# Windowed attention inside a macaron block: value projection into block-diagonal form with head-masked weights

## Chip, cores and metric

The kernel runs on one core of a Trainium2 chip. The metric is the device time of one execution in microseconds (us), lower is better. The engines of a core work side by side, each through its own list of instructions in order, and wait for one another on semaphores: PE (TensorE, matmuls; its weight loads are shown as PEld), DVE (VectorE), ACT (ScalarE), POOL (GpSimd) and SP, which starts DMAs. PE reads SBUF and writes PSUM, a memory of eight banks of 128 partitions by 512 f32.

## The reference

A "macaron" block on `x` of shape (16, 256, 128), in f32: half a mixture-of-experts feed-forward, windowed attention, the other half of the feed-forward.

```python
x = x + 0.5 * moe(layernorm(x))         # 8 experts, two per token, hidden 512
x = x + attention(layernorm(x))         # 16 heads of 8
x = x + 0.5 * moe(layernorm(x))         # the same weights again
# attention
q, k, v = (x @ W.T, split into 16 heads of 8, for W in Wq, Wk, Wv)
scores  = q k^T / sqrt(8), kept where |i - j| <= 16, in row 0 and in column 0
out     = (softmax(scores) v, heads joined) @ Wo.T
```

## The kernel before

**Stages.** The program first routes all tokens to experts (to some 122 us), works through 39 tiles of 256 token rows of the first feed-forward (to some 270 us), then runs the attention stage (270 to about 680 us), in which the routing of the second feed-forward is interleaved, and then the 39 tiles of the second feed-forward.

**The attention stage** is a software pipeline over the 16 batches (sequences of 256 tokens). `batches` calls `attention_step(i, ...)` on each engine for i from −2 to 17; the middle ones run in a hardware loop of two steps a turn. In step i an engine projects batch i+1 (`project`), does scores and softmax of batch i (`middle`), finishes batch i−1 (`finish`), and routes batch i−2 for the second feed-forward (`route`). There is no scheduler: each engine goes through the order written in its own `attention_step`, and only semaphores tie them.

**Heads.** The 16 heads are 4 groups (`g`) of 4 heads (`h`). The sequence is cut in 8 blocks of 32 queries; a block of queries sees two blocks of 32 keys out of 9 (the sequence is padded by 16 on either side: `aT`, 128 x 288, is the normalised input, transposed and padded). Probabilities of one block and one group stand as 128 rows, 4 heads by 32 keys. So that one matmul can weigh the values of four heads, the values must stand in block-diagonal form: `vbd[32 h + key, block, g, h', 0:8]` holds the value of head h' where h' = h, and zero elsewhere; a ninth column of ones gives the sum of the probabilities.

**How `vbd` is filled.** POOL copies `aT` into `aTr`, in which each block of 32 tokens stands four times side by side (L508). With such a block as the stationary operand PE computes, for each of the 9 blocks, a 128 x 128 product in which rows 32 h to 32 h + 31 hold the values of the 32 tokens for h = 0 to 3, with all heads in the columns (L1347). ACT then copies, from each of the four row strips, only the columns of its own head into `vbd` (`values`, L706): 4 copies for each of 3 PSUM banks. `vbd` is zeroed once at the start (L458), so the other cells stay zero.

**Order of the projections.** PE's `project_slots` goes through nine outputs ("slots") of half a bank to a bank: 1 and 2 are queries, 3 to 6 keys, 7 to 9 values. They share banks 4, 5 and 0 to 3, so value slot 7 waits until DVE has read query slot 1 (`slot_free`, `qk_done`, L1207), slot 8 for slot 2 and slot 9 for slot 3. Slot 9 also holds plain values of the whole batch (L1353, L1355), which ACT copies to `vp` (L712). Around them PE does, in order: transpose of the normalised input (L1222), queries (L1338), keys (L1341), router logits (L1371), values (L1347 to L1355), transpose of the finished attention (L1245), scores of token 0 (L1255), positions within experts (`route_p`, L1382 to L1387), output projection (L1267), scores of the next batch (L1279, L1286), and the weighing of values (L1304, L1311, L1319, L1326).

DVE's order in a step: add the expert results, layernorm statistics (L251 to L275), row maxima `mx` (L893), subtraction (L899), transpose of the probabilities (L938), `qrow` and `krow` (L916), choice of experts (`choose`, L978 to L993), `g_neg`, the maximum of token 0's scores (L947, waits for L1255), `assign` (L1010 to L1028, waits for L1387), residual (L957). POOL's order: normalisation (L582, L587), merging of the attention with token 0 (L544 to L562), `aTr` (L508), `mxd` (L517), `k0` and `q0` (L524, L526), and the scatter of routed rows (L601), which waits for the tags that DVE and ACT write (L743).

All f32 matmuls appear in the trace as two records each, called passes below.

Of the kernel before, what the change touches and what calls it, by code (L numbers as in the profile page):

```python
# [5 lines left out]
ALU = mybir.AluOpType  # L6
# [7 lines left out]
P = 128  # L14
# [6 lines left out]
def macaron_kernel(nc, x, Wq, Wk, Wv, Wo, Wr, br, W1, b1, W2, b2, out):  # L21
    B, S, D = x.shape
# [13 lines left out]
    HD, NH, WIN = 8, 16, 16  # L36
    HP, HG = 4, 4
    QB = 32
    NQ = S // QB
# [9 lines left out]
    SLOTS = 9  # L49
# [3 lines left out]
    with ExitStack() as ctx:  # L53
        def sb(name, shape, dt=F32):
            return ctx.enter_context(nc.sbuf_tensor(name, shape, dt))

        def sem(name):
            return ctx.enter_context(nc.semaphore(name))
# [74 lines left out]
        z = banks[0:4]  # L133
# [6 lines left out]
        wnat = sb("wnat", [P, 4, D])  # L140
        wqr, wkr = sb("wqr", [P, HG, P]), sb("wkr", [P, HG, P])
        wvT, woT = sb("wvT", [P, D]), sb("woT", [P, D])

        identb = sb("identb", [P, P], BF16)
        maskb = sb("maskb", [P, NQ, 2 * QB], BF16)
# [8 lines left out]

        axn = sb("axn", [P, 2, D])
        aT = sb("aT", [P, PADS])
        aTr = sb("aTr", [P, NQ + 1, HP, QB])
        hi_q, hi_k = sb("hi_q", [P, 2, 2 * S], F16), sb("hi_k", [P, HG, PADS], F16)
        qrow = sb("qrow", [P, 2, HG, S], F16)
        krow = sb("krow", [P, 2, HG, PADS], F16)  # L160
# [68 lines left out]
        o_full, mg_chain, dd_done, ee_done, mden_done, mrec_done, att_done = (  # L229
            sem(n) for n in ("o_full", "mg_chain", "dd_done", "ee_done", "mden_done", "mrec_done", "att_done"))  # L230
        atT_full, atT_done, wo_full, res_done = (sem(n) for n in ("atT_full", "atT_done", "wo_full", "res_done"))
        aTr_done = sem("aTr_done")

        signs_chain, lack_done, ob_done, beside_done = (
            sem(n) for n in ("signs_chain", "lack_done", "ob_done", "beside_done"))
# [5 lines left out]
        PLACE_LINKS = 9  # L241
        TABLE_LINKS = 24 + TURN - 2
        N_WEIGHT_LOADS = 7
        N_CONSTS = 10
        b1t_done = sem("b1t_done")
        taken_reset = sem("taken_reset")
        b1_full, b1_done = sem("b1_full"), sem("b1_done")
# [172 lines left out]
        def _(pool):  # L420
# [7 lines left out]
            for a, v in ((ones16, 1.0), (before, 1.0), (tri_e, 1.0), (no_token, 0.0)):  # L428
# [15 lines left out]
                           allow_small_or_imprecise_dtypes=True).then_inc(const_done, 1)  # L444
            nc.gpsimd.iota(tile_no[:, :], [[1, TILES]], base=0, channel_multiplier=0,
                           allow_small_or_imprecise_dtypes=True).then_inc(const_done, 1)
            n = [0]

            def settle(ins):
# [44 lines left out]
            def attention_step(i, odd, fetch, project, middle, finish, route):  # L494

                if project or route:
                    norms(i, par(i, odd), project, route)
                if finish:
                    pool.wait_ge(ob_done, i)
                    nc.gpsimd.tensor_tensor(ahead[:, :], o_sb[:, S0_AT:S0_AT + NM], o_sb[:, MT_AT:MT_AT + NM],  # L500
                                            ALU.subtract).then_inc(dd_done, 1)
                    merge(i - 1, 1 - par(i, odd))
                if project:

                    pool.wait_ge(aT_done, i + 2)
                    if middle:
                        pool.wait_ge(pj_full, SLOTS * (i + 1))
                    nc.gpsimd.tensor_tensor(  # L508
                        aTr[:, :, :, :],
                        aT[:, :].rearrange("p (q k) -> p q k", k=QB)[:, :, None, :].broadcast_to([P, NQ + 1, HP, QB]),  # L510
                        ones[:, :, None, None].broadcast_to([P, NQ + 1, HP, QB]), ALU.mult).then_inc(aTr_done, 1)
                if middle:

                    pool.wait_ge(mx_done, i + 1)
                    if finish:
                        pool.wait_ge(o_full, i)
                    nc.gpsimd.tensor_tensor(  # L517
                        mxd[:, :, :, :],
                        mx[:, :, :].rearrange("p g q -> p q g")[:, :, :, None].broadcast_to([P, NQ, HG, HP]),
                        strip[:, None, None, :].broadcast_to([P, NQ, HG, HP]), ALU.mult).then_inc(mxd_done, 1)  # L520
                if project:
                    u = 1 - par(i, odd)
                    pool.wait_ge(qk_done, 6 * (i + 1) + 6)
                    nc.gpsimd.tensor_tensor(k0[:, u, :, :], krow[:, u, :, WIN:WIN + 1].broadcast_to([P, HG, HP]),  # L524
                                            strip[:, None, :].broadcast_to([P, HG, HP]), ALU.mult).then_inc(bd_done, 1)
                    nc.gpsimd.tensor_tensor(q0[:, u, :, :], qrow[:, u, :, 0:1].broadcast_to([P, HG, NH]),  # L526
                                            strip16[:, :, :], ALU.mult).then_inc(bd_done, 1)
                if route:
                    scatter(1, i - 2, par(i, odd))
# [99 lines left out]
        def _(act):  # L629
# [5 lines left out]
            def turn_weights():  # L635
                act.wait_ge(b1_full, 1)
                nc.scalar.copy(b1T[:, :], gT[1][:, 0:E * HC]).then_inc(b1_done, 1)

                act.wait_ge(wT_full, 1)
                for k, w in enumerate((wqr, wkr)):  # L640
                    nc.scalar.activation(
                        w[:, :, :].rearrange("p g (h r d) -> p (g h) r d", h=HP, d=HD),
                        z[0][:, k * D:(k + 1) * D].rearrange("p (h d) -> p h d", d=HD)[:, :, None, :]
                        .broadcast_to([P, NH, 4, HD]),
                        ACT.Copy, scale=HD ** -0.5 if k == 0 else 1.0).then_inc(wT_done, 1)
                nc.scalar.copy(wvT[:, :], z[0][:, 2 * D:3 * D]).then_inc(wT_done, 1)
                nc.scalar.copy(woT[:, :], z[0][:, 3 * D:4 * D]).then_inc(wT_done, 1)

            def attention_step(i, odd, fetch, project, middle, finish, route):
# [49 lines left out]
            def values(b, u, finish):  # L699

                for k in range(7, 10):
                    act.wait_ge(pj_full, SLOTS * b + k)
                    first, m = 4 * (k - 7), (4 if k < 9 else 1)
                    for j in range(HP):
                        sj = slice(QB * j, QB * (j + 1))
                        last = nc.scalar.copy(  # L706
                            vbd[sj, u, first:first + m, :, j, 0:HD].rearrange("p q g d -> p (q g) d"),
                            slots[k][sj, 0:m * D].rearrange("p (n h d) -> p n h d", h=HP, d=HD)[:, :, j, :])
                    last.then_inc(vb_done, 1)
                if finish:  # L710
                    act.wait_ge(att_done, b - 1)
                nc.scalar.copy(vp[:, u, :, :], slots[9][:, D:4 * D].rearrange("p (t d) -> p t d", t=3)  # L712
                               ).then_inc(vp_done, 1)
                if finish:
                    turned_output(b - 1)
# [468 lines left out]
        def _(pe):  # L1184
            def turn_weights():

                pe.wait_ge(weights_loaded, 16 * N_WEIGHT_LOADS)
                nc.tensor.transpose(gT[1][:, 0:E * HC], b1n[:, :], ident[0:E * HC, 0:E * HC]).then_inc(b1_full, 1)
                pe.wait_ge(b1_done, 1)
                for k in range(4):  # L1190
                    last = nc.tensor.transpose(z[0][:, k * D:(k + 1) * D], wnat[:, k, :], ident[:, :])
                last.then_inc(wT_full, 1)
                pe.wait_ge(wT_done, 4)

            def slot_free(b, k, middle, route):

# [133 lines left out]
            def project_slots(b, which, middle, route):  # L1330

                pe.wait_ge(aT_done, b + 1)
                for k in which:
                    slot_free(b, k, middle, route)
                    o = slots[k]
                    if k < 3:
                        for n in range(2):
                            last = nc.tensor.matmul(o[:, n * S:(n + 1) * S], wqr[:, 2 * k - 2 + n, :],  # L1338
                                                    aT[:, WIN:WIN + S], start=True, stop=True)
                    elif k < 7:  # L1340
                        last = nc.tensor.matmul(o[:, 0:PADS], wkr[:, k - 3, :], aT[:, :], start=True, stop=True)  # L1341
                    else:
                        if k == 7:
                            pe.wait_ge(aTr_done, b + 1)
                        for n in range(4 if k < 9 else 1):
                            q = 4 * (k - 7) + n
                            last = nc.tensor.matmul(  # L1347
                                o[:, n * D:(n + 1) * D],
                                aTr[:, q, :, :].rearrange("p h k -> p (h k)"), wvT[:, :],
                                start=True, stop=True)  # L1350
                        if k == 9:
                            for t in range(NT_B):
                                nc.tensor.matmul(o[:, (t + 1) * D:(t + 2) * D], aT[:, WIN + t * P:WIN + (t + 1) * P],  # L1353
                                                 wvT[:, :], start=True, stop=True)
                            last = nc.tensor.matmul(o[:, 3 * D:4 * D], aT[:, WIN:WIN + 1].broadcast_to([P, P]),  # L1355
                                                    wvT[:, :], start=True, stop=True)
                    last.then_inc(pj_full, 1)
# [142 lines left out]
```

## Time and profile before

| | |
|---|---|
| times of three runs | 867.51, 869.04, 870.63 us; median 869.04 |
| profiled execution, from first to last instruction | 865.1 us |
| mean granted TensorE clock | 0.924 of full speed |
| PE / PE weight loads / DVE busy | 595.7 / 481.9 / 655.8 us (69, 56, 76% of the span) |
| ACT / POOL busy | 359.4 / 490.8 us (42, 57%) |
| copy `aTr`, POOL, L508 | 16 instructions, 33.7 us |
| value products, PE, L1347 | 288 passes |
| evictions into `vbd`, ACT, L706 | 192 instructions, 45.4 us |

The profiled execution has no time of its own beside its span; the span runs from the first to the last instruction of the program, and the median of the runs lies 3.9 us above it. Busy time of an engine is the time in which one of its instructions was running; matmuls are pipelined, so their times overlap and a group's busy time is not the sum of them. A time in brackets such as `[0.51 <-PE psum L1255]` says how long the engine had been idle and what ended the wait. TensorE's clock has two levels here, 2.4 GHz (granted 1.00) and 1.2 GHz (0.50).

### The profile page before, as it was taken

The page shows a single profiled execution, that of the slowest core. Times are in us where ns is not written, and L with a number is a line of the kernel's source. Part 1 is how long each engine was busy: PE and PEld are TensorE (multiplying, and loading weights), DVE is VectorE, ACT ScalarE, POOL GpSimd, SP SyncE. Part 2 cuts the span into 40 slices and gives each one's busy share as a digit, 9 for nine tenths or more (in the row PEclk, how much of TensorE's full clock was granted, in tenths as well). Part 3 has the DMA queues.
Part 4 walks back from the last instruction along what each step waited for, and adds up shares of the span by engine and source line. Part 5 has one row for each costly group of instructions (what it writes and reads, how often), then busy time and mean ns, then how long its engine had stood idle before and what let it go on. Part 6 is the DMA issues. An engine that isn't in the chain of part 4 may idle for free.

```text
span 865.1 us, 27122 instructions
## 1 busy us (share of the span) xinstructions
PE 595.7 (69%) x8869; PEld 481.9 (56%) x8886; DVE 655.8 (76%) x2130; ACT 359.4 (42%) x1084; POOL 490.8 (57%) x724
## 2 busy tenths in 40 slices
PE   0533019999992778787787878787752299999920
PEld 0422017778782566676666666666641178787810
DVE  6665638888884687888888888888965388888843
ACT  0211405555560455544444445555520155565500
POOL 7477754777774333555555555555553057777730
PEclk9999999999997899999899999999975599999965
DMA  9111232222222000000000000000000422222237
GB/s 283 50 50 52 72 71 63 73 76 73 73 71 62 13 14 15 27 27 26 24 24 24 24 24 24 24 14 15 14 14 16 84 67 73 73 73 78 67 117 198
DMA packets 63434, 49.06 MB, mean 57 GB/s; under 512 B 7602, under 2 KB 56786, under 8 KB 63380
## 3 DMA queue, kind: packets, MB, share of 16 engines
q1 hardware_dynamic: 52116, 28.53, 12.9%
q0 software_dynamic: 9088, 18.76, 6.5%
q10 hardware_dynamic: 2176, 1.07, 0.8%
q8 instruction: 32, 0.52, 0.3%
q14 instruction: 22, 0.18, 0.1%
HBM read 25.36 MB, written 22.97 MB: 56 GB/s over the span
## 4 chain that ended last, share of the span: by engine, by line
PE 33%; POOL 28%; issue 14%; DVE 9%; ACT 8%; DMA 5%; SPq 1%; POOLq 1%; ACTq 0%; DVEq 0%
POOL dispatch_rows L601 13%; PE psum L1434 5%; ACT vbd L706 4%; PE psum L1415 4%; POOL aTr L508 3%; PE psum L1416 3%; PE psum L1417 3%; PE psum L1435 3%; PE psum L1436 3%; POOL result_rows L614 3%; PE psum L1347 3%; PE psum L1426 2%; PE psum L1404 2%; DMA xn<-result_rows 1%; POOL att L554 1%
## 5 line engine op out<-in xcount | busy, mean ns | idle before, releaser
L614 POOL DMA_INDIRECT result_rows<-ysb,y_row x156 | 181.9, 1166 | 57.0 <-issue 57.0
L601 POOL DMA_INDIRECT dispatch_rows<-xn,slot_i x128 | 133.1, 1040 | 40.9 <-issue 40.9
L770 ACT ACTIVATE r<-psum,b_t 128x256 f32<-128x256 f32 x312 | 122.4, 475 | 26.3 <-PE psum L1417 23.0
L1434 PE MATMUL psum<-w2h,rh 128*128 x624 | 115.0, 222 | 0.6 <-DVE rl L1115 0.4
L1436 PE MATMUL psum<-w2h,rl 128*128 x624 | 113.6, 219 | 0.0
L1435 PE MATMUL psum<-w2l,rh 128*128 x624 | 113.6, 219 | 0.0
L593 POOL TENSOR_TENSOR carrier<-ones 128x1 f32<-128x1 f32 x102 | 21.2, 208 | 155.5 <-ACT xn L743 101.0
L1115 DVE TENSOR_TENSOR rl<-r,rh 128x512 f16<-128x512 f32 x156 | 100.5, 685 | 0.0
L1111 DVE CAST rh<-r 128x512 f16<-128x512 f32 x156 | 66.4, 427 | 38.8 <-ACT r L770 36.0
L1415 PE MATMUL psum<-gh,w1h 128*128 128x256 f16 x312 | 86.8, 278 | 1.4 <-DVE gl L1106 0.7
L1416 PE MATMUL psum<-gl,w1h 128*128 128x256 f16 x312 | 86.6, 278 | 0.0
L1417 PE MATMUL psum<-gh,w1l 128*128 128x256 f16 x312 | 86.5, 277 | 0.0
L758 ACT COPY meta<-xg 128x4 f32 (+1 forms) x78 | 15.1, 194 | 130.4 <-PE psum L1404 130.4
L1404 PE MATMUL psum<-ident,xg 128*128 128x128 f32 x156 | 32.4, 291 | 51.3 <-DMA xg<-dispatch_rows 51.2
L1434 PEld LDWEIGHTS psum<-w2h,rh 128*128 128x128 f16 x624 | 60.7, 97 | 11.9 <-issue 1.0
L1319 PE MATMUL psum<-vbd,probT 128*32 128x36 f32 x2048 | 60.0, 201 | 2.1 <-issue 2.1
L1435 PEld LDWEIGHTS psum<-w2l,rh 128*128 128x128 f16 x624 | 61.1, 98 | 0.1
L706 ACT COPY vbd<-psum 32x128 f32<-32x128 f32 (+1 forms) x192 | 45.4, 237 | 37.7 <-PE psum L1347 34.1
L1436 PEld LDWEIGHTS psum<-w2h,rl 128*128 128x128 f16 x624 | 61.0, 98 | 0.0
L1319 PEld LDWEIGHTS psum<-vbd,probT 128*32 128x32 f32 x2048 | 58.1, 114 | 2.6 <-issue 2.6
L1347 PE MATMUL psum<-wvT,aTr 128*128 128x128 f32 x288 | 39.0, 294 | 19.4 <-POOL aTr L508 18.6
L1106 DVE TENSOR_TENSOR gl<-psum,gh 128x256 f16<-128x256 f32 x78 | 32.4, 415 | 22.0 <-ACT gh L759 22.0
(225 smaller groups left out, 1515.9 us busy)
## 6 DMA issues: line engine op xcount, KB each, us to landing
xg<-dispatch_rows SPq DMA_DIRECT2D x78, 130.0 KB
yg<-result_rows SPq DMA_DIRECT2D x32, 128.0 KB
xn<-result_rows SPq DMA_DIRECT2D x32, 128.0 KB, 2.9
result_rows<-ysb,y_row POOLq DMA_INDIRECT x156
xres<-in_L_attn_x_dram SPq DMA_DIRECT2D x4, 512.0 KB, 6.1
w1f<-in_L_ffn_W_dram SPq DMA_DIRECT2D x1, 2048.0 KB, 9.4
dispatch_rows<-xn,slot_i POOLq DMA_INDIRECT x128
out_dram<-xres SPq DMA_DIRECT2D x4, 512.0 KB, 3.5
```

The costliest lines, as they stand in the source:

```text
L601: pool.indirect_dma_start(xs, bass.IndirectOffsetOnAxis(ap=slot_i[:, u, k, t:t + 1], axis=0), xn[:, place_of(ffn, m, u, t), k, :], None).t ...
L614: pool.indirect_dma_start(ys, bass.IndirectOffsetOnAxis(ap=y_row[:, u, h:h + 1], axis=0), ysb[:, u, h, :], None).then_inc(stored[u], 16)
L706: last = nc.scalar.copy(vbd[sj, u, first:first + m, :, j, 0:HD].rearrange("p q g d -> p (q g) d"), slots[k][sj, 0:m * D].rearrange("p (n h ...
L770: ins = nc.scalar.activation(r[:, u, j, :], hidden, ACT.Relu, bias=b1_t[:, bass.ds(t, 1), j], scale=1.0 / WSCALE)
L1115: nc.vector.tensor_tensor(rl[:, u, 2 * h:2 * h + 2, :], r[:, u, 2 * h:2 * h + 2, :], rh[:, u, 2 * h:2 * h + 2, :], ALU.subtract).then_inc( ...
L1319: last = nc.tensor.matmul(ob[QB * j:QB * (j + 1), at:at + HP * (HD + 1)], probT[:, g * NQ + q, part, :], vbd[:, u, q + part, g, :, :].rear ...
L1415: nc.tensor.matmul(o, wh, gh[:, u, :], start=True, stop=False)
L1416: nc.tensor.matmul(o, wh, gl[:, u, :], start=False, stop=False)
L1417: last = nc.tensor.matmul(o, wl, gh[:, u, :], start=False, stop=True)
L1434: nc.tensor.matmul(o, rh[:, u, j, a], wh, start=False, stop=False)
L1435: nc.tensor.matmul(o, rh[:, u, j, a], wl, start=False, stop=False)
L1436: last = nc.tensor.matmul(o, rl[:, u, j, a], wh, start=False, stop=(j == HC - 1))
```

## The change

The weights are masked instead of the evictions. `wv_head[:, h, :]` is the transposed value weight with all columns zero but those of heads h of each group (4 masks, 128 x 512 f32). It is zeroed by POOL with the other constants and filled by ACT once, with four strided copies out of PSUM. For each block of 32 tokens, PE multiplies the 128 x 32 block of `aT` itself (stationary) with each of the four masked weights, and puts the four products on the four row strips of the PSUM bank, that is on four column groups of the array: 36 matmuls of 32 output rows instead of 9 of 128. The bank then holds block-diagonal values with zeros, and ACT copies it with one instruction over all 128 partitions. POOL's copy `aTr` and the waits tied to it go.

```diff
+        wv_head = sb("wv_head", [P, HP, D])
-        aTr = sb("aTr", [P, NQ + 1, HP, QB])
-        aTr_done = sem("aTr_done")
-        N_CONSTS = 10
+        N_CONSTS = 11
...
+            nc.gpsimd.memset(wv_head[:, :, :], 0.0).then_inc(const_done, 1)
...
-                if project:
-
-                    pool.wait_ge(aT_done, i + 2)
-                    if middle:
-                        pool.wait_ge(pj_full, SLOTS * (i + 1))
-                    nc.gpsimd.tensor_tensor(
-                        aTr[:, :, :, :],
-                        aT[:, :].rearrange("p (q k) -> p q k", k=QB)[:, :, None, :].broadcast_to([P, NQ + 1, HP, QB]),
-                        ones[:, :, None, None].broadcast_to([P, NQ + 1, HP, QB]), ALU.mult).then_inc(aTr_done, 1)
...
                 nc.scalar.copy(wvT[:, :], z[0][:, 2 * D:3 * D]).then_inc(wT_done, 1)
+                for h in range(HP):
+                    last = nc.scalar.copy(
+                        wv_head[:, h, :].rearrange("p (g h d) -> p g h d", g=HG, h=HP)[:, :, h, :],
+                        z[0][:, 2 * D:3 * D].rearrange("p (g h d) -> p g h d", g=HG, h=HP)[:, :, h, :])
+                last.then_inc(wT_done, 1)
...
-                    for j in range(HP):
-                        sj = slice(QB * j, QB * (j + 1))
-                        last = nc.scalar.copy(
-                            vbd[sj, u, first:first + m, :, j, 0:HD].rearrange("p q g d -> p (q g) d"),
-                            slots[k][sj, 0:m * D].rearrange("p (n h d) -> p n h d", h=HP, d=HD)[:, :, j, :])
-                    last.then_inc(vb_done, 1)
+                    nc.scalar.copy(
+                        vbd[:, u, first:first + m, :, :, 0:HD].rearrange("p q g h d -> p (q g h) d"),
+                        slots[k][:, 0:m * D].rearrange("p (n d) -> p n d", d=HD)).then_inc(vb_done, 1)
...
-                pe.wait_ge(wT_done, 4)
+                pe.wait_ge(wT_done, 5)
...
-                        if k == 7:
-                            pe.wait_ge(aTr_done, b + 1)
                         for n in range(4 if k < 9 else 1):
                             q = 4 * (k - 7) + n
-                            last = nc.tensor.matmul(
-                                o[:, n * D:(n + 1) * D],
-                                aTr[:, q, :, :].rearrange("p h k -> p (h k)"), wvT[:, :],
-                                start=True, stop=True)
+                            for h in range(HP):
+                                last = nc.tensor.matmul(o[QB * h:QB * (h + 1), n * D:(n + 1) * D],
+                                                        aT[:, QB * q:QB * (q + 1)], wv_head[:, h, :],
+                                                        start=True, stop=True)
```

## Rows read from the trace of the kernel before

**Rows 1.** POOL's waits, 290 to 625 us: total us, times, longest us

```profile
POOL carrier L593 <- ACT xn L743: 76.5, 13, 7.3
```

**Rows 2.** DVE's waits, 290 to 625 us

```profile
DVE g_neg L947 <- PE psum L1255: 16.7, 15, 5.1
```

**Rows 3.** One step in order of time: start us, us, engine, line, what, count [idle]

```profile
500.92 1.35 DVE L916 SCALAR_TENSOR_TENSOR qrow<-hi_q,neg_q,psum 128x512 f16<-128x512 f16 x2
...
501.17 2.11 POOL L508 TENSOR_TENSOR aTr<-aT,ones 128x1152 f32<-128x1152 f32 x1
501.28 0.51 PE L1371 MATMUL psum<-wr,xT 128*128 128x8 f32 x4
...
503.42 2.25 PE L1347 MATMUL psum<-wvT,aTr 128*128 128x128 f32 x18 [1.64 <-POOL aTr L508]
...
504.59 2.99 ACT L706 COPY vbd<-psum 32x128 f32<-32x128 f32 x12 [2.45 <-PE psum L1347]
...
506.75 0.17 DVE L993 TENSOR_TENSOR both<-one 128x16 f16 x1
...
507.33 0.20 PE L1382 MATMUL psum<-both,before 128*128 128x8 f16 x2
...
507.44 0.41 DVE L947 TENSOR_REDUCE g_neg<-psum 16x1 f32<-16x256 f32 x1 [0.51 <-PE psum L1255]
...
507.78 0.15 DVE L1010 TENSOR_TENSOR place<-psum,taken 128x16 f32<-128x16 f32 x1
```

**Rows 4.** The step before it, in order of time

```profile
481.02 2.25 PE L1347 MATMUL psum<-wvT,aTr 128*128 128x128 f32 x18 [0.27 <-POOL aTr L508]
...
485.04 0.41 DVE L947 TENSOR_REDUCE g_neg<-psum 16x1 f32<-16x256 f32 x1 [0.48 <-PE psum L1255]
```

**Rows 5.** Two products with 32 output rows, in order of time

```profile
490.28 0.27 PE L1311 MATMUL psum<-mxd,fold 128*32 128x32 f32 x8
...
490.37 3.51 PE L1319 MATMUL psum<-vbd,probT 128*32 128x36 f32 x125
```

**Rows 6.** Groups by line, attention stage: count, busy us, mean ns, idle us

```profile
L1311 PE MATMUL psum<-mxd,fold 128*32 128x32 f32 x112 | 3.8, 207 | 0.0
...
L706 ACT COPY vbd<-psum 32x128 f32<-32x128 f32 x128 | 34.0, 266 | 35.6 <-PE psum L1347 34.1
...
L675 ACT CAST hi_q<-psum 128x512 f16<-128x512 f32 x32 | 17.4, 578 | 6.5 <-PE psum L1338 6.5
```

**Rows 7.** Steps −1 and 0 in order of time

```profile
288.62 2.17 PE L1347 MATMUL psum<-wvT,aTr 128*128 128x128 f32 x18
...
292.73 0.48 ACT L712 COPY vp<-psum 128x384 f32<-128x384 f32 x1
...
308.07 0.46 ACT L687 ACTIVATE g_exp<-psum,g_neg 16x256 f32<-16x256 f32 x1
```

**Rows 8.** Setup and first tile in order of time

```profile
6.24 0.51 POOL L463 MEMSET maskb<- 128x512 bf16 x1
...
18.82 1.09 PE L1363 MATMUL psum<-ident,xn 128*128 128x128 f32 x4 [18.82 <-DVE xn L848]
...
126.02 0.19 ACT L758 COPY meta<-xg 128x4 f32<-128x4 f32 x1 [21.34 <-PE psum L1404]
```

**Rows 9.** Step 1's value products, and `g_neg` of two later steps

```profile
323.17 3.06 PE L1347 MATMUL psum<-wvT,aTr 128*128 128x128 f32 x18 [2.78 <-POOL aTr L508]
...
373.27 0.41 DVE L947 TENSOR_REDUCE g_neg<-psum 16x1 f32<-16x256 f32 x1 [2.15 <-PE psum L1255]
...
418.96 0.41 DVE L947 TENSOR_REDUCE g_neg<-psum 16x1 f32<-16x256 f32 x1 [1.98 <-PE psum L1255]
```

**Rows 10.** Windows: us, busy PE PEld DVE ACT POOL, clock, DMA, GB/s

```profile
365.36:368.77 3.41, 1.77 (x16) 1.66 (x15) 3.32 (x9) 0.98 (x4) 2.95 (x5) 1.00 0.01 2
368.77:372.19 3.42, 3.42 (x18) 3.29 (x17) 1.80 (x11) 2.24 (x9) 0.00 (x0) 0.50 0.02 5
...
474.59:478.00 3.41, 3.41 (x8) 2.75 (x9) 3.41 (x6) 2.86 (x6) 2.18 (x6) 0.50 0.00 0
```

## The prediction, made before the change was run

> **What bounds the kernel now.** I read the page first (busy shares, the 40 slices, the chain that ended last), then the waits of each engine over the attention stage, then one step of its loop in order of time, then the granted clock by windows. The page's chain runs through POOL's copy `aTr`, the value matmuls of L1347 and the evictions of L706, which is exactly what the change touches, and it invites the conclusion that all of that time is to be had. The waits say otherwise. POOL stands 76.5 us waiting for the row tags [rows 1], so 2.1 us less on POOL is no gain by itself. DVE hardly waits for anybody: over the stage from 290 to 625 us its one large wait is 16.7 us in 15 pieces at `g_neg`, for L1255 on PE [rows 2]. DVE goes through its step of some 22 us in order with almost no other gap, so DVE sets the step, and what the change can return is this wait, plus what the first steps lose elsewhere. Ahead of L1255 on PE stands the value group, and it waits for `aTr`.
>
> The reader should see this in one step [rows 3]. PE is done with L1371 at 501.79 and could begin L1347, whose bank is free when the first half of the `qrow` pair is done at about 501.6; it begins at 503.42, 1.64 us of that waiting for `aTr`. L1347 to L1255 are issued in order, and `g_neg` starts 4.02 us after L1347. DVE finished L993 at 506.92 and stood 0.51 us. In a step in which PE's clock was at its lower level shortly before (granted 0.50 of 2.4 GHz until 478.0, [rows 10]) L1371 is late itself, and L1347 waits for `aTr` only 0.27 us, with nearly the same wait, 0.48, at `g_neg` [rows 4].
>
> **The change part by part.** *The copy.* 16 POOL instructions of 2.11 us go, with their two waits. POOL comes to `mxd` and to the wait for `krow` earlier and then stands longer for the tags; worth nothing on POOL. On PE the start of L1347 moves to 501.75, 1.67 us earlier, in an undisturbed step [rows 3], and by at most 0.27 us in one like [rows 4].
>
> *The matmuls.* Nine of 128 columns become 36 of 32 output rows each, four on four column groups. Each f32 matmul shows as two passes (18 records for 9), and 18 passes take 2.25 us, 0.125 each [rows 3]. The new group has 72 passes of the same 128 moving columns. If four groups run side by side, it takes 18 × 0.125 = 2.25 us, as now. The nearest row is the `fold` product L1311, also f32, 128 rows on 32 columns, four matmuls on four column groups: its 8 passes fill 0.27 us, first start to last end, and one lasts 0.207 of it, so they start within some 0.07 us; L1319, which stays on one column group for 16 passes, needs 3.51/125 = 0.028 us a pass [rows 5, 6]. 7 × 0.028 would be 0.20, so the four groups overlap, at 36% or better. At 36% the new group takes 72 × 0.125 × 0.36 = 3.2 us; that is the upper end, 2.25 the lower. I take 2.5, since passes of 0.125 us hide the launching of their neighbours better than passes of 0.028: 0.25 more than now. Without overlap it would be 9.0 us, and these rows speak against it.
>
> The Trainium skill has a rule that speaks against the change: "TensorE: Matmul & The Clock Gate", Part 3, The mechanism, says that matmuls keep strict program order and that only weight loads are pulled ahead. Were the two passes of each matmul issued in that order, only the second of one and the first of the next would overlap; the eight passes of L1311 within 0.07 us don't look like it [rows 5]. The same page's table of measured packings gives 2.38 times for three column tiles, by which the group would take some 3.8 us at most (an estimate); no run here shows that figure.
>
> *What this gives an undisturbed step.* `g_neg` could start at 501.75 + 4.02 + 0.25 = 506.0, before L993 ends (506.92), so its wait goes, at 3.2 us too (506.7). Late next is L1010, which needs the products of L1382 and its followers: now L1382 starts at 507.33, behind L1255, and L1010 at 507.78, 0.45 later. With L1255 out of the way L1382 starts some 0.06 after L993, so L1010 comes at about 507.4: 0.4 us of gain, not 0.51. After that DVE runs as now.
>
> *The evictions.* Twelve ACT copies of 32 partitions, 3.0 us together [rows 3], become three over 128 partitions. ACT's time goes by elements of a partition: 128 take 0.266, and 512 from PSUM take 0.578 in `hi_q` [rows 6]. So 2 × 0.58 + 0.27 = 1.43 us, 1.57 less. In the steady loop that lies off DVE's path, but it is needed there: with the old evictions `vp` and the output's L1267 would come right behind the new `g_neg`. In the first two steps it is on the path. In step −1 the evictions and `vp` (292.73 + 0.48 = 293.2) hold the scores [rows 7]. There L1347 starts at 288.62, behind PE's own work, so no copy is saved; the last value bank is ready 2.5 us, six more passes (0.7) and some 0.2 of their end later, at 292.0, then 0.27 and 0.48: 292.75, 0.45 earlier. In step 0 `g_exp` starts at 308.07 behind `vp` again [rows 7], and moves by about as much. Together 0.9 (0 to 1.5).
>
> *Setup.* One memset of 128x512 f32 on POOL (0.51 for as many bf16 elements) ends long before PE's first work at 18.8. Four ACT copies of 128x32, at most 0.27 each [rows 6], 1.1 us, stand ahead of ACT's weight casts; ACT then waits 21.3 us for the first tile, which comes behind POOL's scatter [rows 8]. PE's wait for the weights takes in one copy more, and all engines' wait for the constants one memset more, under the same cover. All this costs nothing; without that cover 0.5 and 1.1.
>
> **The sum.** Of the 16.7 us at `g_neg`:
> - Step 1 has 5.1 [rows 2]. There L1347 waits 2.78 for `aTr` and then takes 3.06 us instead of 2.25, the clock falling within it [rows 9]. Its start moves by 1.67 as above, the 0.8 likely go with it, 0.25 come on top: 2.2 (1.4 to 3.1, with the matmuls behind it).
> - Two steps have 2.15 and 1.98 [rows 9]. In the first, the stretch ahead had PE busy 1.77 of 3.41 us, with L1347's wait for `aTr` in it, and then the granted clock was 0.50, so 1.2 GHz, through L1347 to L1245 [rows 10]. Without that idle time the clock likely stays; 1.6 each, 3.2 (0.8, the undisturbed gain, to 4.1).
> - The other twelve hold 16.7 − 5.1 − 4.1 = 7.5; step 0's is counted above. Of eleven, six as in [rows 3] give 0.4 each, five as in [rows 4] nothing, since 0.27 of earlier start meets 0.25 of longer group: 2.4 (0 to 4.4).
>
> 2.2 + 3.2 + 2.4 + 0.9 = 8.7 us. The profiled span of 865.1 becomes 856.4. The median of the three runs is 869.0, 3.9 above the span; with the same 3.9, 860.3. By the ends: 2.2 to 13.1 us, 855.9 to 866.8.
>
> **The rivals.**
> *The passes overlap only in pairs* (slower). The group takes 36 × 0.125 + 0.125 = 4.6 us, 2.35 more than now. An undisturbed step has its `g_neg` 2.35 − 1.67 = 0.7 later, a disturbed one 2.1 later: 6 × 0.7 + 5 × 2.1 = 14.7, and the first three steps lose about 3.5: some 18 us, 887. It decides from a group of 3.9 us (2.5 plus the slack of 0.9 and the wait of 0.5). Against it stands L1311; for it that L1311's passes are short, and that no row shows four f32 streams of 128 columns at once. Chance 0.10. This is what the Trainium skill's order of issue ("TensorE: Matmul & The Clock Gate", Part 3) would do here.
> *No overlap.* 9.0 us, 5.1 later in each of 15 steps: 76 us, 945. 0.03.
> *The clock takes it back.* PE ends its step earlier and idles longer before L1222, so more steps look like [rows 4]. For it: already now a stretch with PE half idle is followed by the lower level [rows 10]. Against: there DVE's wait was no longer than elsewhere [rows 4], so nothing is lost. The steady 2.4 and half of the 3.2 go; 4 us remain or less: 865. 0.10.
> *The path was never here*: POOL's scatters set the step, and DVE's wait only absorbs slack; then nothing changes, 869. Against: scatters start from DVE's tags, so they move with them. 0.04.
>
> **How the numbers follow.** The forecast holds 0.73, at 855.9 to 866.8. The likeliest is 860.3. With the clock's case the range goes to 868, and leaves out the slower rivals (0.13) and part of the last one. A change below 0.3%, 2.6 us, can't be told from none: faster takes the forecast (0.72) and most of the clock's case (0.07); same the rest of these and the last rival, 0.08; slower 0.13.
>
> **What would show it.** Right: no `aTr` on POOL; L1347's group in 2.2 to 3.2 us, beginning right behind L1371; L706 three per step at about 0.58, 0.58, 0.27; DVE's wait at `g_neg` from 16.7 to under 8 us; an undisturbed step 0.4 shorter. Wrong: the group above 3.9 us, a new wait of DVE at L1010 or L957 as large as the old one, or steps as long as now with the wait gone.

## The result and the profile after

The changed kernel takes 859.29 us (median of 4 runs, 857.48 to 860.50), the kernel before 868.27 beside it (866.73 to 870.63). The medians lie 9.0 us apart; the ratio of the runs is 0.9885, 95% interval 0.9854 to 0.9916, that is 1.15% or 10.0 us. Forecast were 860.3 us and, for the span, 856.4; the profiled span is 855.6. The forecast held. One of its terms did not, and the study is mostly about that one. One execution of a kernel below, the evictions alone, took 2973.86 us beside 860 to 867 for its other eleven and is left out of the figures.

Line numbers move with the diff: values L1339 (before L1347), plain values L1344 and L1346, evictions L700 (L706), `g_neg` L940 (L947), scores of token 0 L1248 (L1255), `mx` L886 (L893).

One step of the changed kernel in order of time, the lines that answer to [rows 3]:

```profile
448.73 0.51 PE L1362 MATMUL psum<-wr,xT 128*128 128x8 f32 x4
...
449.17 2.17 PE L1339 MATMUL psum<-wv_head,aT 128*32 128x128 f32 x72
450.32 0.59 ACT L700 COPY vbd<-psum 128x512 f32<-128x512 f32 x1 [0.99 <-PE psum L1339]
...
452.24 0.27 ACT L700 COPY vbd<-psum 128x128 f32<-128x128 f32 x1 [0.47 <-PE psum L1346]
...
453.44 0.17 DVE L986 TENSOR_TENSOR both<-one 128x16 f16 x1
453.53 0.41 DVE L940 TENSOR_REDUCE g_neg<-psum 16x1 f32<-16x256 f32 x1
453.67 0.20 PE L1373 MATMUL psum<-both,before 128*128 128x8 f16 x2 [0.41 <-DVE both L986]
...
453.99 0.17 DVE L1003 TENSOR_TENSOR place<-psum,taken 128x16 f32<-128x16 f32 x1
```

The value group begins right behind L1362, with no wait. Its 72 passes fill 2.17 us where 18 filled 2.25 [rows 3]: four products on four column groups cost what one wide product cost. `g_neg` has no bracket any more, it follows `both` at once, and now PE waits for `both`. Two views of one group show how far the passes overlap; here the same group cut off after 35 and after 255 ns:

```profile
449.17 0.32 PE L1339 MATMUL psum<-wv_head,aT 128*32 128x128 f32 x4
449.17 0.52 PE L1339 MATMUL psum<-wv_head,aT 128*32 128x128 f32 x10
```

Four passes have begun within 35 ns. The groups of ACT by line and form over the stage (count, busy us, mean ns, idle us) show the evictions:

```profile
L700 ACT COPY vbd<-psum 128x512 f32<-128x512 f32 x32 | 18.8, 587 | 19.6 <-PE psum L1339 19.6
...
L700 ACT COPY vbd<-psum 128x128 f32<-128x128 f32 x16 | 4.2, 265 | 7.5 <-PE psum L1346 7.5
```

So 2 × 0.587 + 0.265 = 1.44 us a step for some 3.0, and 128 elements of 128 partitions take what 128 of 32 took [rows 6]. The waits over 285 to 620 us (total us, times, longest us):

```profile
POOL carrier L584 <- ACT xn L736: 67.2, 13, 5.6
...
PE psum L1215 <- POOL axn L578: 31.0, 13, 2.9
...
DVE g_neg L940 <- PE psum L1248: 5.9, 8, 2.0
...
DVE krow L909 <- ACT hi_k L678: 1.4, 4, 0.4
```

DVE's wait at `g_neg` went from 16.7 us [rows 2] to 5.9. New is a small wait at `krow`, and PE waits 31.0 us for `axn`, for which the kernel before waited 19.0 (the same view of it):

```profile
PE psum L1222 <- POOL axn L587: 19.0, 14, 2.1
```

**Where the time came from.** The first instruction of DVE's step is `mx`. Its starts, from the timelines of both kernels:

| `mx` of batch | before | after | gained since the line above |
|---|---|---|---|
| 0 | 295.67 | 294.63 | 1.04 |
| 1 | 313.32 | 311.84 | 0.44 |
| 2 | 335.70 | 331.38 | 2.84 |
| 3 | 357.77 | 352.48 | 0.97 |
| 4 | 381.17 | 373.79 | 2.09 |
| 5 | 403.62 | 395.87 | 0.37 |
| 6 | 426.85 | 417.19 | 1.91 |
| 15 | 623.06 | 612.67 | 0.73, in nine steps |

10.4 us are gained at the end of the stage, and 0.9 of these are lost behind it (the spans differ by 9.5). The table's point is its last line: of 10.4 us, 9.7 are there by the `mx` of batch 6, and the nine steps of the running pipeline give almost nothing, though their waits at `g_neg` are mostly gone. Before, two of these steps took 44.31 us (22.40 + 21.91); after, 44.38, unequally shared:

```profile
417.19 2.36 DVE L886 TENSOR_REDUCE mx<-psum 128x16 f32<-128x1024 f32 x2
...
440.25 2.36 DVE L886 TENSOR_REDUCE mx<-psum 128x16 f32<-128x1024 f32 x2 [0.21 <-DVE rstd L274]
...
461.58 2.35 DVE L886 TENSOR_REDUCE mx<-psum 128x16 f32<-128x1024 f32 x2
```

These are steps of 23.06 and 21.33. Windows of the changed kernel over that pair (us, busy time of PE, PEld, DVE, ACT, POOL, granted clock, DMA) say what the long one has:

```profile
439.50:442.90 3.40, 0.48 (x3) 0.20 (x2) 3.08 (x6) 0.32 (x2) 3.21 (x7) 1.00 0.06 20
442.90:446.30 3.40, 3.05 (x7) 2.52 (x8) 3.40 (x5) 3.12 (x7) 1.42 (x6) 0.50 0.00 0
446.30:463.40 17.10, 14.32 (x393) 11.94 (x392) 15.11 (x63) 6.79 (x21) 7.87 (x15) 1.00 0.10 31
463.40:470.20 6.80, 5.61 (x14) 4.14 (x15) 6.66 (x9) 4.38 (x10) 4.55 (x11) 0.50 0.00 0
```

PE is granted 0.50 of full speed (1.2 GHz) for 3.4 us in the short step and for 6.8 in the long one; the kernel before had one stretch of 3.4 us in a pair ([rows 10], the next ones at 519.0 and 563.3). In order of time, the long step shows what that costs:

```profile
464.13 0.66 PE L1215 MATMUL psum<-ident,axn 128*128 128x128 f32 x2 [2.92 <-POOL axn L578]
...
469.25 2.58 PE L1334 MATMUL psum<-aT,wkr 128*128 128x288 f32 x8
470.84 1.97 DVE L909 SCALAR_TENSOR_TENSOR krow<-hi_k,neg_k,psum 128x288 f16<-128x288 f16 x4 [0.35 <-ACT hi_k L678]
...
472.10 2.17 PE L1339 MATMUL psum<-wv_head,aT 128*32 128x128 f32 x72
...
476.23 0.41 DVE L940 TENSOR_REDUCE g_neg<-psum 16x1 f32<-16x256 f32 x1 [0.45 <-PE psum L1248]
```

PE stands 2.92 us before the transposes of L1215 (at most 2.1 before the change), then does queries and keys at the low clock and comes to the value group 10.52 us behind its step's `mx`; in the short step it is 8.92 (449.17 − 440.25). The start that the copy's removal gave is eaten by late keys: `krow` waits, and `g_neg` again. This reading is what the runs below put to the test.

Not all of the 1.7 us between the two steps is the clock's. Before the change the steps of a pair differed by 0.49 us too, yet `place` came 14.21 us behind `mx` in both, with the low stretch (485.38 − 471.17) and without it (507.78 − 493.57, [rows 3]): the 0.49 lies in DVE's own instructions and gaps behind the residual. After the change `place` comes 15.00 us behind `mx` in the long step and 13.74 in the short one (453.99 − 440.25), so about 1.26 us go to the low clock and the rest to the old difference. The lines of the kernel before, then the long step's `place`:

```profile
471.17 2.36 DVE L893 TENSOR_REDUCE mx<-psum 128x16 f32<-128x1024 f32 x2
...
485.38 0.15 DVE L1010 TENSOR_TENSOR place<-psum,taken 128x16 f32<-128x16 f32 x1
...
493.57 2.36 DVE L893 TENSOR_REDUCE mx<-psum 128x16 f32<-128x1024 f32 x2 [0.21 <-DVE rstd L275]
```

```profile
476.58 0.15 DVE L1003 TENSOR_TENSOR place<-psum,taken 128x16 f32<-128x16 f32 x1
```

### The profile page after: what moved, and what is told of

Its sections match the earlier page's. It is cut to its first block, busy times and chain, and to the rows that moved or that the text cites. A ratio compares the mean times of both kernels' runs of the same rounds, so it can differ in the third digit from the quotient of the medians.

```text
span 855.6 us, 28686 instructions
## 1 busy us (share of the span) xinstructions
PE 599.4 (70%) x9749; PEld 482.7 (56%) x9750; DVE 656.3 (77%) x2130; ACT 339.7 (40%) x944; POOL 457.0 (53%) x709
## 4 chain that ended last, share of the span: by engine, by line
PE 41%; POOL 19%; DVE 17%; issue 12%; DMA 6%; ACT 3%; SPq 1%; ACTq 0%; DVEq 0%; POOLq 0%
POOL dispatch_rows L592 12%; PE psum L1425 5%; PE psum L1331 5%; PE psum L1406 4%; PE psum L1407 3%; PE psum L1408 3%; PE psum L1426 3%; PE psum L1427 3%; POOL result_rows L605 3%; PE psum L1339 2%; PE psum L1417 2%; PE psum L1395 2%; PE psum L1334 2%; DMA result_rows<-ysb,y_row 2%; DMA xn<-result_rows 2%
## 5 line engine op out<-in xcount | busy, mean ns | idle before, releaser
L1331 PE MATMUL psum<-aT,wqr 128*128 128x256 f32 x128 | 48.9, 548 | 7.4 <-ACT aT L655 7.4
L1395 PEld LDWEIGHTS psum<-ident,xg 128*128 128x128 f32 x156 | 16.6, 146 | 54.4 <-DMA xg<-dispatch_rows 51.9
```

## The experiments

**1. The copy alone, and the evictions alone.** The first kernel is the one before without `aTr`: 36 products on four column groups with the unmasked weights, the twelve evictions as they were. The second is the changed one with POOL's copy put back and PE waiting for it.

```diff
# copy alone, from the kernel before (aTr and its semaphore gone)
-                            last = nc.tensor.matmul(o[:, n * D:(n + 1) * D],
-                                aTr[:, q, :, :].rearrange("p h k -> p (h k)"), wvT[:, :], ...)
+                            for h in range(HP):
+                                last = nc.tensor.matmul(o[QB * h:QB * (h + 1), n * D:(n + 1) * D],
+                                                        aT[:, QB * q:QB * (q + 1)], wvT[:, :], ...)
# evictions alone, from the changed kernel
+                    nc.gpsimd.tensor_tensor(aTr[:, :, :, :], ...).then_inc(aTr_done, 1)   # POOL
+                        if k == 7:
+                            pe.wait_ge(aTr_done, b + 1)
```

> The kernel before without POOL's copy: PE takes the 36 matmuls of 32 output rows, but on the unmasked weights, and ACT keeps its twelve evictions. Theory: the gain comes from the earlier start of the value group on PE. Then only what the evictions gave in steps -1 and 0 is missing (1.0 + 0.5 us in the traces of before and after): about 861 us, 1.5 above the changed kernel. Rival, that the evictions made the gain: at least two thirds of it missing, 866 or more.

> The changed kernel with POOL's copy kept, and with PE's wait for it: masked weights and three evictions, but the value group starts as late as before. The copy is written to a buffer that is idle in this stage and read by nobody. Theory: about 1.5 us faster than before, 867. Rival, that the evictions made the gain: 860 to 862.

Measured: copy alone 857.88 us against 866.85 (ratio 0.9905, 0.9879 to 0.9931), evictions alone 862.66 (0.9954, 0.9938 to 0.9970). So 8.2 us from the copy and 4.0 from the evictions, where both together gave 10.0; the three intervals leave room for a plain sum. That the evictions made the gain is ruled out. With the copy alone the median is 1.4 us below the changed kernel's instead of 1.5 above, while by the ratios to the kernel before beside each it is 0.2% slower: the runs can't tell a difference of this size. Three starts of `mx` with the copy alone:

```profile
378.48 2.35 DVE L882 TENSOR_REDUCE mx<-psum 128x16 f32<-128x1024 f32 x2
...
400.32 2.36 DVE L882 TENSOR_REDUCE mx<-psum 128x16 f32<-128x1024 f32 x2 [0.21 <-DVE rstd L273]
421.64 2.36 DVE L882 TENSOR_REDUCE mx<-psum 128x16 f32<-128x1024 f32 x2
```

Here a pair takes 43.16 us, 1.15 less than before: that is the steady gain undisturbed, 0.58 a step, and while it lasted the low stretches were of 3.4 us. From 509.9 on this kernel has stretches of 6.8 us as well, and a pair takes 44.32. `place` in three steps, the first with a low stretch of 3.4 us, the second with none, the third with one of 6.8:

```profile
435.39 0.17 DVE L999 TENSOR_TENSOR place<-psum,taken 128x16 f32<-128x16 f32 x1
...
443.47 2.36 DVE L882 TENSOR_REDUCE mx<-psum 128x16 f32<-128x1024 f32 x2 [0.21 <-DVE rstd L273]
...
457.21 0.17 DVE L999 TENSOR_TENSOR place<-psum,taken 128x16 f32<-128x16 f32 x1
...
508.18 2.35 DVE L882 TENSOR_REDUCE mx<-psum 128x16 f32<-128x1024 f32 x2
...
523.12 0.15 DVE L999 TENSOR_TENSOR place<-psum,taken 128x16 f32<-128x16 f32 x1
```

That is 13.75, 13.74 and 14.94 us behind `mx` (421.64, 443.47, 508.18). Without the copy, too, a stretch of 3.4 us costs next to nothing (0.26 at most, in the step from 464.80), and one of 6.8 costs 1.2. With the evictions alone the steady steps stay as before (21.90 and 22.39), and `g_neg` waits nearly as long in total:

```profile
DVE g_neg L952 <- PE psum L1260: 15.5, 15, 3.7
```

Of its 4.0 us I had expected 1.5. The start gives most of that in its trace (`mx` of batch 0 comes 0.74 earlier, step 0 takes 0.50 less); steps 1 and 3 (21.31 for 22.38, 21.90 for 23.40) and step 5 (21.88 for 23.23) give 3.9 more, and step 13 loses 1.4 (22.91 for 21.49), where a low stretch fell on the value group. In the early steps the low stretches lie at 357.9, 381.8 and 402.3, no longer on it. So steps 3 and 5 became 1.50 and 1.35 us shorter with PE waiting for the copy as before. That the place of these stretches can make the early steps cheaper was not in the prediction.

**2. Does the place of the low stretches carry the gain?** The kernel before with DVE given more to do ahead of the stage, which shifts everything behind it.

```diff
+                if isinstance(i, int) and i == -2:
+                    nc.vector.memset(prob[:, 0:16, :], 0.0)
+                    nc.vector.memset(prob[:, 16:32, :], 0.0)
```

> The kernel before, with two spare memsets on DVE ahead of the attention stage that begin it some 1 to 2 us later; nothing else. Theory: of the gain, some 3 to 4 us come from two steps (and part of step 1) in which PE's lower clock happened to fall on the value group of the kernel before, so a mere shift can move these falls away, as the run with the evictions alone seems to do: 0 to 3 us faster than before in spite of the added work. Rival, that these falls belong to the kernel and come back after any shift: 1 to 2 us slower.

Measured 867.37 against 866.83 (1.0000, 0.9989 to 1.0012), between theory and rival: no gain and no loss. The profiled execution was the fastest of the twelve, 864.37 us. In it step 1 waits 3.5 us for `g_neg` instead of 5.1, while step 2 has the longer wait, 2.4, that steps 3 and 5 had, and the total is 13.5 us instead of 16.7. So the hits (steps in which a low stretch falls on the value group) can move and get fewer by a mere shift, and in one execution place alone was worth some 3 us of waits, not 10; over all executions the shift gave nothing. How the hits fall in the executions that were not profiled, no run shows.

**3. What does the wait for the copy cost, and what POOL's time?** The changed kernel with POOL's copy back, and nobody waiting for it (the same lines as above without `pe.wait_ge`).

> The changed kernel with POOL's copy kept, 2.1 us in each step, but with no one waiting for it (it goes to an idle buffer and is read by nobody). Theory: POOL's time is worth nothing, only PE's wait was; 859, within 2 us of the changed kernel. Rival, that POOL's load itself is on the path, by way of mxd, k0, q0 or the scatter: at least half of what the run with the evictions alone lost to the changed kernel comes back, 861 or more.

Measured 858.78 us (0.9906, 0.9886 to 0.9926), the changed kernel's time. The 2.11 us of POOL are worth nothing; what the copy cost was PE's wait. The evictions-alone kernel differs from this one by that wait only, and is some 4 us slower (0.9954 against 0.9906, and the intervals do not touch).

**4. Is it the column groups?** The same 36 products with the heads in the outer loop, so that up to four products, eight passes, in a row stay on one column group.

```diff
-                        for n in range(4 if k < 9 else 1):
-                            q = 4 * (k - 7) + n
-                            for h in range(HP):
+                        for h in range(HP):
+                            for n in range(4 if k < 9 else 1):
+                                q = 4 * (k - 7) + n
```

> The changed kernel with the loop over heads outside the loop over blocks, so that up to eight passes in a row stay on one column group; the same 36 matmuls. Theory: the 2.17 us of the group hang on four column groups side by side. With passes of 0.112 us one after the other, and some overlap where the column group changes, the group takes 5.4 to 8.1 us, 3.2 to 5.9 more; DVE's wait at g_neg grows by that in nearly every step, and the time by 40 to 75 us, to 900 to 935. Rival, that PE has slack here or that the order does not matter: the group under 3 us and the time within 1% of the changed kernel.

Measured, one run: 892.09 us. The group in order of time, and DVE's wait:

```profile
373.52 4.55 PE L1339 MATMUL psum<-wv_head,aT 128*32 128x128 f32 x72
```

```profile
DVE g_neg L940 <- PE psum L1248: 37.7, 14, 4.3
```

Twice the time for the same products, though less than the 5.4 to 8.1 us and 900 to 935 expected: two neighbouring heads still overlap. The first pass of the second head starts at 373.987, 6 ns behind the fifth pass of the first head and before its last three (374.090, 374.199, 374.308). The order of the loop over heads is what makes the change pay: with this one it costs 25 us against the kernel before. The time of the prediction's rival with overlap in pairs (4.6 us, 887) fits this kernel, and not the changed one.

**5. Can PE be kept at the high clock?** Two tries to fill its idle time with spare products, 32 behind the weighing, or 12 just ahead of the transposes of L1215.

```diff
# first
+                    for _ in range(32):
+                        nc.tensor.matmul(gb[:, 416:512], ones16[:, :], before[:, 0:96], start=True, stop=True)
# second
+                    pe.wait_ge(centred, i + 2)
+                    for _ in range(12):
+                        nc.tensor.matmul(gb[:, 416:512], ones16[:, :], before[:, 0:96], start=True, stop=True)
```

> The changed kernel with 32 spare f16 matmuls (128 x 128 by 96 columns, into unused PSUM columns) behind the weighing of the values, where PE now idles 2.8 to 2.9 us before the transpose of the next input; about 1.8 us at the full clock. Theory: the steady loop gained nothing because PE's clock falls to 1.2 GHz in every step, and every second step is 1.7 us longer than its neighbour (23.05 and 21.33). With PE busy in that stretch the clock stays, all steps take about 21.3, and some 8 us are gained: 851. Rival, that the longer steps have another cause, or that the clock falls all the same: the time within 2 us of the changed kernel, or longer by up to 10 us where the spare matmuls push back the transpose.

> The changed kernel with 12 spare f16 matmuls (some 0.7 us) in the middle of PE's idle stretch, held back until POOL has centred the next input, so that idle time is left before and behind them. Theory: the idle stretch lets the clock fall for 6.8 us in every second step, which costs 1.2 us for each pair of steps; broken up, it does so less often: 853 to 857. Rival, as in the run with 32 of them: the clock falls all the same or stays low for longer: 859 or more.

The first took 880.95 us (1.0145, 1.0114 to 1.0176), slower than both kernels. PE's waits and a step in order of time show why:

```profile
PE psum L1275 <- issue: 16.3, 5, 4.2
```

```profile
394.01 0.63 PE L1275 MATMUL psum<-maskb,identb 128*128 128x512 bf16 x1 [4.03 <-issue]
```

```profile
392.01:405.66 13.65, 9.70 (x263) 8.32 (x266) 9.40 (x30) 0.29 (x2) 6.43 (x10) 0.50 0.16 42
```

Once in a turn of the loop, at the head of its first step, PE now stood 4.0 us without waiting for anything that the profile shows; in the kernels without filler L1272 follows L1260 directly. Within that gap the clock fell, and it stayed at 0.50 for 13.65 us, through the scores and the weighing, for which DVE then waited up to 7.0 us. So this run says nothing on whether a filler keeps the clock: it made a gap of its own, and what fills that gap stays open. The second has no such gap and took 858.22 us (0.9910, 0.9883 to 0.9938), the changed kernel's time. Its window and PE's waits:

```profile
444.92:451.75 6.83, 6.17 (x16) 4.51 (x17) 6.73 (x9) 4.86 (x11) 4.00 (x10) 0.50 0.00 0
```

```profile
PE psum L1211 <- POOL xn L573: 19.7, 13, 2.1
...
PE psum L1219 <- POOL axn L578: 2.9, 10, 1.2
```

The idle time is split, its longest piece is 2.1 us as before the change, and the clock falls for 6.8 and 3.4 us a pair all the same. That PE's longer idle time ahead of L1215 is the cause of the longer stretches is therefore not shown.

**6. Do the low stretches over queries and keys set the long steps?** If so, less work on PE between `aT` and the value group must shorten them, and in the kernel before, where the group waits for the copy, it must do nothing. Half of each query projection is left out in the loop, in both kernels.

```diff
                     if k < 3:
-                        for n in range(2):
+                        for n in range(2 if isinstance(b, int) else 1):
```

> The changed kernel, in whose hardware loop half of each query projection (one of its two matmuls a slot) is left out, so that the scores of those batches are not the reference's. Theory, that in the long steps (23.05 us against 21.33) the low clock over queries and keys brings PE late to the value group: PE comes to it 1.0 us earlier at the high clock and 1.9 at the low one; the waits of 0.35 at krow and 0.45 at g_neg go, the long steps come to 21.3 to 22.1, and some five of them give 4 to 6 us: 853 to 855. Rival 1, that the long steps come from work behind the values (scores, transposes) at the low clock: steps stay 21.33 and 23.05, 858 to 859. Rival 2, that PE, with more idle time, is given the lower clock for longer still: the low stretches grow beyond 6.8 + 3.4 us a pair and the time is 858 or more.

> The kernel before with the same half of the query projections left out in the loop (scores not the reference's). Theory: there the value group waits for the copy of the input, not for the queries, so an earlier end of the queries gives nothing in steps at the high clock and little in the others (the wait for the copy was 0.27 us there): within 1 us of 866.8. Rival, that the length of the query group is on the path whatever the kernel: 4 to 6 us less, as in the changed kernel.

From the changed kernel: 854.23 us against 868.91 (0.9847, 0.9820 to 0.9873). From the kernel before: 869.65 (1.0013, 0.9994 to 1.0032). The steps of the first, and its longest low stretch:

```profile
416.37 2.36 DVE L886 TENSOR_REDUCE mx<-psum 128x16 f32<-128x1024 f32 x2
...
438.73 2.35 DVE L886 TENSOR_REDUCE mx<-psum 128x16 f32<-128x1024 f32 x2 [0.21 <-DVE rstd L274]
...
460.05 2.35 DVE L886 TENSOR_REDUCE mx<-psum 128x16 f32<-128x1024 f32 x2
...
481.87 2.35 DVE L886 TENSOR_REDUCE mx<-psum 128x16 f32<-128x1024 f32 x2 [0.21 <-DVE rstd L274]
503.12 2.35 DVE L886 TENSOR_REDUCE mx<-psum 128x16 f32<-128x1024 f32 x2
```

```profile
418.48:425.31 6.83, 5.93 (x15) 4.24 (x16) 6.68 (x10) 5.00 (x12) 4.27 (x11) 0.50 0.00 0
```

Steps of 22.36, 21.32, 21.82, 21.25 in place of 23.06 and 21.33, though low stretches of 6.8 us are still there. And in the kernel before:

```profile
DVE g_neg L947 <- PE psum L1255: 17.6, 14, 5.1
```

No gain, as its 16.7 had been. So after the change PE's way from `aT` to L1248 sets the steps that hold a low stretch of 6.8 us: with less work on it, such a step takes 22.36 in place of 23.06 where it is the longer of its pair (the stretch at 418.48), and 21.25 where it is the shorter (483.3), no more than with no such stretch. The two ratios to the kernel before (0.9847 and 0.9885) have intervals that overlap, so it is these steps that carry the reading, not the total. In the kernel before, queries are not on the path, with stretches of 3.4 us; whether the wait for the copy would have covered one of 6.8 too, no run shows.

No version with the whole computation beat the changed kernel by more than a run can tell: copy alone, unwaited copy and the second filler lie within 1.5 us of it, in ratios whose intervals overlap.

## Why the prediction was right, and where it was not

**The value group.** Taken at 2.5 us between 2.25 and 3.2, measured 2.17 in every step. L1311, whose eight passes start within 0.07 us [rows 5], was the right row to go by, but its 36% did not carry over: four passes begin within 35 ns, little beside the 0.12 us (2.17/18) in which one pass follows another on its column group. The Trainium skill ("TensorE: Matmul & The Clock Gate", Part 3, The mechanism) lets matmuls of different tiles overlap, but says that they start and end in strict program order; the prediction applied that order to the two passes of each matmul and got 4.6 us. The trace agrees on the overlap and not on the order: in experiment 4 passes start ahead of earlier ones of another column group, and its group comes to 4.55 us because neighbours share a column group.

**The undisturbed step.** Taken 0.4 us, with L1010 late next; measured 0.58 (experiment 1, and 21.91 to 21.33). The order of events came as forecast: `g_neg` right behind `both`, then L1373, then `place` 6.39 us behind `qrow` (453.99 − 447.60) for 6.86 [rows 3], which is 0.47; the last 0.1 lies between `place` and `mx`.

**Step 1** gave 2.84 (taken 2.2, up to 3.1); **the two steps hit by the clock** 2.09 and 1.91, 4.0 together (taken 3.2, up to 4.1); **steps −1 and 0** 1.04 + 0.44 = 1.5 (taken 0.9, up to 1.5). All three came near their upper ends; the group, 0.3 us shorter than taken, stands in each of them. For the two hit steps the number came out in part by luck. They were to gain because the clock "likely stays" once PE's idle time is gone; but it fell no less often, at 378.0, 398.5 and 419.0, only not on a value group, and with PE's wait kept the same two steps gained 1.50 and 1.35 (experiment 1, evictions alone). What is left beside the place of the stretches is about the undisturbed step's 0.58. The evictions' 1.43 us was met (1.44). Setup and POOL's time were worth nothing, as said: the value group of step −1 starts at 288.45 for 288.62, and experiment 3 shows the latter.

**The step that failed** is the eleven steady steps, "2.4 (0 to 4.4)". Steps 2 and 4 gave 0.97 + 0.37, the other nine 0.73 together: 2.1 us, so the sum came out, but not by "six as in [rows 3] give 0.4 each, five as in [rows 4] nothing". In the running pipeline one step of a pair gained 0.58 (21.91 to 21.33) and the other lost 0.66 (22.40 to 23.06). The rival in which the clock takes it back named this, and I set it aside because before the change a step with the low clock had no longer wait than others [rows 4]. That row holds for its stretch of 3.4 us, and still does with the copy gone (experiment 1: 13.75 us to `place` for 13.74). What it left out is that PE's low stretches could grow: after the change one of each pair lasts 6.8 us, queries and keys at 1.2 GHz are on the path there (experiment 6), and it costs 1.2 to 1.3 us, more than the 1.15 that a pair had gained. One of the prediction's own signs of being wrong, steps as long as now with the wait gone, did appear. Why the stretches grew stays open. The rival in turn was wrong on the two hit steps, which gave more than the forecast.

**Not foreseen** are the 0.9 us lost behind the stage. No run looked into them.

## What to carry to other kernels

When a wait goes, price the work behind it at the lower clock too, and for longer stretches of it than the trace before has: a row that shows "no harm" speaks for its own stretch only (3.4 us cost next to nothing here, with the wait and without it; 6.8 cost 1.2). Products of 32 output rows on four column groups cost no more than one of 128 when the column group changes with every instruction, so a replication made only to fill the array's columns can be dropped; the order of the loops decides. Judge a pipeline's gain from the starts of one instruction step by step: here 9.7 of 10.4 us came from the start-up, part of it from where the low stretches happened to fall, and no mean over the stage shows that.

## What the runs showed of the hardware that was not expected

- f32 products on four column groups ran side by side: 72 passes of about 0.27 us in 2.17 us; with four products (eight passes) in a row on one column group, 4.55.
- Passes on different column groups did not start in program order: in experiment 4 the pass that ends value slot 7, the one that signals its semaphore, starts at 375.709, behind three passes of slot 8 (375.387, 375.521, 375.630).
- The granted clock fell in a running loop to 0.50 once in a pair of steps before (3.4 us of 44.3) and twice after (10.2 of 44.4), with nearly the same work; splitting PE's idle time with 12 spare products left that as it was. What decides the longer stretches is open.
- 32 spare instructions in PE's loop body brought a gap of 4.0 us once a turn, with no wait in the profile, and 22 us more than the changed kernel.
